# A two-layer hypergraph convolution with a residual norm: the last sample's norm moved to other engines, and new orders of work

## The diff under test

The last sample's norm no longer uses GpSimd. Block 0 is summed by VectorE while it is written, and ScalarE makes the mean, the squared sum, the root, the centred copy and the scaled result. Block 1 keeps statistics on VectorE, takes its root on ScalarE and its reciprocal and scaling on VectorE. Sample 2's root is ScalarE's too, with reciprocal and scaling on VectorE. The last two stores leave from ScalarE's and SyncE's queues. The second bias arrives by its own broadcast load, without its matmul. One cut of w1 and one scaling of edges change engine, one call of Sqrt is made at the start, some counting semaphores become one for each sample, and all four engine lists are reordered.

```diff
+                sp.wait_ge(fin_made[n], B)
+                sp.dma_start(out[n], res[:, n]).then_inc(stored, 16)
+            def store_last(b):
+                sp.wait_ge(last_fin_made[b], 1)
+                sp.dma_start(out[N - 1, :, b], res[:, N - 1, b]).then_inc(stored, 16)
...
+            sp.dma_start(b2_in[:], b1_b2[DH:DH + D].partition_broadcast(P)).then_inc(b2_loaded, 16)
...
-            for n in range(N - 1):
-                sp.wait_ge(fin_made, B * (n + 1))
-                sp.dma_start(out[n], res[:, n]).then_inc(stored, 16)
-            for b in range(B):
-                sp.wait_ge(last_fin_made, b + 1)
-                sp.dma_start(out[N - 1, :, b], res[:, N - 1, b]).then_inc(stored, 16)
+            store(0)
+            store(1)
+            store(2)
+            store_last(1)
...
-            def last_out_rstd(b):
-                pool.wait_ge(mvo_made, tile(N - 1, b))
-                pool.tensor_scalar(var_o[:, N - 1, b:b + 1], mv_o[:, N - 1, b, 1:2], EPS * HALF * HALF, None,
-                                   ALU.add).then_inc(last_varo_made, 1)
-                pool.wait_ge(last_varo_made, b + 1)
-                pool.tensor_tensor(rstd_o[:, N - 1, b:b + 1], var_o[:, N - 1, b:b + 1], minus_half[:, 0:1],
-                                   ALU.pow).then_inc(rstdo_made, 1)
...
+            pool.memset(eps_quarter[:], EPS * HALF * HALF).then_inc(consts_made, 1)
+            pool.wait_ge(consts_made, 7)
             cut_row0(0)
             cut_row0(1)
             cut_w1(0)
-            cut_x(1)
             cut_w1(1)
             cut_row0(2)
+            cut_x(1)
+            cut_row0(3)
             cut_x(2)
-            cut_row0(3)
+            make_skip(0)
+            make_skip(1)
+            cut_x(3)
             widen_beta(0)
-            cut_x(3)
+            make_skip(2)
             widen_beta(1)
-            make_skip(0)
             hidden_rstd(0)
-            make_skip(1)
             cut_y(0, 0)
             cut_y(0, 1)
             hidden_rstd(1)
-            make_skip(2)
-            make_skip(3)
+            hidden_rstd(2)
             cut_y(1, 0)
             cut_y(1, 1)
-            hidden_rstd(2)
             out_rstd(0)
+            make_skip(3)
             out_shift(0)
+            cut_y(2, 0)
             hidden_rstd(3)
-            cut_y(2, 0)
             cut_y(2, 1)
+            out_rstd(1)
             cut_y(3, 0)
-            out_rstd(1)
+            out_shift(1)
             cut_y(3, 1)
-            out_shift(1)
-            out_rstd(2)
-            out_shift(2)
-            last_out_rstd(0)
-            last_out_rstd(1)
...
             def halve_b2():
-                act.wait_ge(b2_spread, 1)
-                act.activation(b2_all[:], o_ps[:, 1], ACT.Copy, scale=HALF).then_inc(b2_halved, 1)
+                act.wait_ge(b2_loaded, 16)
+                act.activation(b2_all[:], b2_in[:], ACT.Copy, scale=HALF).then_inc(b2_halved, 1)
...
+            def last_mean():
+                act.wait_ge(last_sum_made, 1)
+                act.activation(minus_last_mean[:], last_sum[:], ACT.Copy, scale=-1.0 / D).then_inc(last_mean_made, 1)
+            def last_squares():
+                act.wait_ge(last_mean_made, 1)
+                act.activation(last_sq[:], res[:, N - 1, 0], ACT.Square, bias=minus_last_mean[:],
+                               accum_out=last_sq_sum[:]).then_inc(last_sq_made, 1)
+            def centre_last():
+                act.wait_ge(last_mean_made, 1)
+                act.activation(last_sq[:], res[:, N - 1, 0], ACT.Identity,
+                               bias=minus_last_mean[:]).then_inc(last_centred, 1)
+            def last_root(b):
+                act.wait_ge(consts_made, 7)
+                if b == 0:
+                    act.wait_ge(last_sq_made, 1)
+                    act.activation(root_o[:, N - 1, 0:1], last_sq_sum[:], ACT.Sqrt, scale=1.0 / D,
+                                   bias=eps_quarter[:]).then_inc(last_root_made[0], 1)
+                else:
+                    act.wait_ge(mvo_made[N - 1], 1)
+                    act.activation(root_o[:, N - 1, 1:2], mv_o[:, N - 1, 1, 1:2], ACT.Sqrt,
+                                   bias=eps_quarter[:]).then_inc(last_root_made[1], 1)
+            def normalise_last_out(b):
+                assert b == 0
+                act.wait_ge(last_rstd_made[0], 1)
+                act.wait_ge(last_centred, 1)
+                act.activation(res[:, N - 1, 0], last_sq[:], ACT.Copy,
+                               scale=rstd_o[:, N - 1, 0:1]).then_inc(last_fin_made[0], 1)
+            def store_last(b):
+                act.wait_ge(last_fin_made[b], 1)
+                act.dma_start(out[N - 1, :, b], res[:, N - 1, b]).then_inc(stored, 16)
+            def roots(n):
+                act.wait_ge(consts_made, 7)
+                act.wait_ge(mvo_made[n], B)
+                act.activation(root_o[:, n], mv_o[:, n, :, 1], ACT.Sqrt, bias=eps_quarter[:]).then_inc(root_made[n], 1)
...
-            act.dma_start(b_rows[0:1], b1_b2.partition_broadcast(1)).then_inc(b_loaded, 16)
+            act.dma_start(b_rows[0:1], b1_b2[0:DH].partition_broadcast(1)).then_inc(b_loaded, 16)
+            act.wait_ge(consts_made, 1)
+            act.activation(one_root[:], ones[:, 0:1], ACT.Sqrt).then_inc(one_root_made, 1)
             cut_row0(0, 0)
             cut_row0(0, 1)
+            scale_edges_hi(0, 1)
             cut_x(0)
+            scale_edges_lo(0, 1)
+            cut_row0(1)
             cut_s(0, 0)
-            cut_row0(1)
             cut_s(0, 1)
+            keep_b1()
             scale_edges_hi(1, 0)
             scale_edges_hi(1, 1)
-            cut_w1(0)
+            cut_a(0)
             cut_w1(1)
+            cut_row0(2)
...
+            cut_t(3, 1)
             cut_y(2, 0)
             normalise_out(0, 0)
             cut_y(2, 1)
-            cut_t(3, 1)
             cut_y(3, 0)
+            cut_y(3, 1)
             normalise_out(0, 1)
-            cut_y(3, 1)
             normalise_out(1, 0)
             normalise_out(1, 1)
-            normalise_out(2, 0)
-            normalise_out(2, 1)
+            roots(2)
+            last_mean()
+            last_squares()
+            last_root(0)
+            last_root(1)
+            centre_last()
+            normalise_last_out(0)
+            store_last(0)
...
+            def normalise_out(n, b):
+                dve.wait_ge(rstdo_made[n], 1)
+                dve.tensor_scalar(res[:, n, b], res[:, n, b], mv_o[:, n, b, 0:1], rstd_o[:, n, b:b + 1],
+                                  ALU.subtract, ALU.mult).then_inc(fin_made[n], 1)
+            def invert_roots(n):
+                dve.wait_ge(root_made[n], 1)
+                dve.reciprocal(rstd_o[:, n], root_o[:, n]).then_inc(rstdo_made[n], 1)
+            def out_shift(n):
+                dve.wait_ge(rstdo_made[n], 1)
+                dve.scalar_tensor_tensor(out=shift_o[:, n], in0=mv_o[:, n, :, 0], scalar=-1.0, in1=rstd_o[:, n],
+                                         op0=ALU.mult, op1=ALU.mult).then_inc(shift_made[n], 1)
+            def add_up_last_first():
+                n = N - 1
+                dve.wait_ge(skip_made, n + 1)
+                dve.wait_ge(last_o_done[0], 1)
+                dve.scalar_tensor_tensor(out=res[:, n, 0], in0=o_of[n][0], scalar=dn[:, n, 0:1], in1=skip[:, n, 0],
+                                         op0=ALU.mult, op1=ALU.add, accum_out=last_sum[:]).then_inc(last_sum_made, 1)
+            def invert_last_root(b):
+                dve.wait_ge(last_root_made[b], 1)
+                dve.reciprocal(rstd_o[:, N - 1, b:b + 1], root_o[:, N - 1, b:b + 1]).then_inc(last_rstd_made[b], 1)
 
             def normalise_last_out(b):
-                dve.wait_ge(rstdo_made, N + b)
+                assert b == 1
+                dve.wait_ge(last_rstd_made[b], 1)
                 dve.tensor_scalar(res[:, N - 1, b], res[:, N - 1, b], mv_o[:, N - 1, b, 0:1], rstd_o[:, N - 1, b:b + 1],
-                                  ALU.subtract, ALU.mult).then_inc(last_fin_made, 1)
+                                  ALU.subtract, ALU.mult).then_inc(last_fin_made[b], 1)
...
             make_h(0, 0)
             make_h(0, 1)
             invert_counts(0)
-            scale_edges_hi(0, 0)
-            scale_edges_hi(0, 1)
             cut_factor_hi(0)
             cut_factor_lo(0)
+            scale_edges_hi(0, 0)
             scale_edges_lo(0, 0)
-            scale_edges_lo(0, 1)
             cut_x(0)
             make_h(1, 0)
             make_h(1, 1)
+            cut_s(0, 0)
+            cut_s(0, 1)
             invert_counts(1)
             clamp_degrees(0)
             cut_factor_hi(1)
-            cut_s(0, 0)
             invert_degrees(0)
-            cut_s(0, 1)
+            cut_factor_lo(1)
             node_scale(0)
-            cut_factor_lo(1)
             scale_edges_lo(1, 0)
+            cut_w1(0)
             scale_edges_lo(1, 1)
             cut_a(0)
             make_h(2, 0)
```

(283 more changed lines are left out.)

22 lines of the change are left out of this document (8 added, 14 removed).

## The program it belongs to

```python
def hypergraph_conv(x, adj, W, b):
    H = (adj != 0); w = adj[:, 0, :]                  # w: first row of adj
    Dn = 1 / einsum('nce,ne->nc', H, w)               # 0 where the sum is 0
    Be = 1 / H.sum(axis=1)
    m = Be[:, :, None] * einsum('nce,nch->neh', H, x @ W.T)
    return Dn[:, :, None] * einsum('nce,neh->nch', H, m) + b
h = relu(hypergraph_conv(x, adj, W1, b1))             # 512 wide
h = layer_norm(h) * gamma + beta
y = hypergraph_conv(h, adj, W2, b2)                   # 256 wide
out = plain_layernorm(x + (y + x))                    # (v - mean) / sqrt(var + 1e-5)
```

## Baseline

| what | value |
|---|---|
| median of 2 runs | 59.91 us (59.88 to 59.94) |
| profiled execution, its own time | 60.06 us |
| span of its slowest core (core 7) | 58.2 us |
| spans of the other cores | 57.2 to 57.8 us |
| mean granted TensorE clock of core 7 | 0.988 of full speed |
| busy: TensorE, VectorE, ScalarE, GpSimd | 50.3, 43.3, 34.2, 29.6 us |

### Profiler output for the unedited kernel

How to read it: one execution, slowest core, us unless ns; L and a number is a source line. 1 busy time by engine, 2 the same in 40 slices (tenths; PEclk the granted TensorE clock), 3 DMA queues, 4 the chain that set the end, 5 groups by cost and what they waited for, 6 DMA issues and landing times.

```text
span 58.2 us, 1131 instructions; the slowest of 8 cores (57.2 to 58.2 us)
## 1 busy us (share of the span) xinstructions
PE 50.3 (86%) x340; PEld 45.7 (78%) x340; DVE 43.3 (74%) x131; ACT 34.2 (59%) x79; POOL 29.6 (51%) x57
## 2 busy tenths in 40 slices
PE   3999958999999999999999999999999999980000
PEld 3998537978898889989998799999999999850000
DVE  3169479169987999799985979459899887969420
ACT  0573238993839987973295278049979556215700
POOL 4110010899090003900499457996465798687820
PEclk9999999999999999999999999999999999999995
DMA  0793899999995000000000000000000000500463
GB/s 0 182 270 51 208 348 365 280 363 148 92 118 100 17 0 0 0 0 0 0 6 0 0 11 0 0 0 0 0 0 0 0 6 0 180 11 0 180 249 111
DMA packets 2744, 4.80 MB, mean 82 GB/s; under 512 B 305, under 2 KB 817, under 8 KB 2738
## 3 DMA queue, kind: packets, MB, share of 16 engines
q1 hardware_dynamic: 2592, 4.59, 32.1%
q10 hardware_dynamic: 146, 0.13, 0.7%
HBM read 3.67 MB, written 1.05 MB: 81 GB/s over the span
## 4 chain that ended last, share of the span: by engine, by line
PE 61%; DMA 10%; POOL 9%; DVE 8%; issue 4%; SPq 1%; POOLq 1%; ACT 1%; DVEq 0%
PE z_ps L783 20%; PE y_ps L783 12%; DMA adj_in<-adj_t 10%; PE a_ps L783 9%; PE s_ps L783 8%; PE t_ps L877 5%; PE o_ps L783 4%; POOL y_lo L276 3%; POOL rstd_o L283 2%; DVE res L614 1%; DVE HT L517 1%; DVE bn_o L619 1%; DVE S_lo L545 1%; POOLq L29 1%; DVE y_all L605 1%
## 5 line engine op out<-in xcount | busy, mean ns | idle before, releaser
L276 POOL TENSOR_TENSOR y_lo<-y_all,y_hi 128x256 fp32r<-128x256 f32 x8 | 5.9, 740 | 2.5 <-ACT y_hi L423 2.5
L419 ACT ACTIVATE t_hi<-t_ps 128x512 fp32r<-128x512 f32 x6 | 3.6, 599 | 5.8 <-PE t_ps L877 5.8
L581 DVE SCALAR_TENSOR_TENSOR pre<-z_ps,dn,b_all 128x512 f32<-128x512 f32 x8 | 5.8, 744 | 1.2 <-PE z_ps L783 1.2
L253 POOL TENSOR_SCALAR beta_w_wide<-ones,beta_w_col 128x128 f32<-128x128 f32 x2 | 1.2, 625 | 9.2 <-DVE w_in L645 9.2
L789 PE MATMUL o_ps<-ones 128*128 128x128 f32 x22 | 4.8, 402 | 1.0 <-POOL ones L299 1.0
L517 DVE TENSOR_SCALAR_CACHE_REDUCE HT<-adj_in 128x256 fp32r<-128x256 f32 x8 | 3.1, 415 | 2.9 <-DMA adj_in<-adj_t 2.9
L789 PEld LDWEIGHTS o_ps<-ones 128*128 128x128 f32 x22 | 4.4, 305 | 1.0 <-POOL ones L299 1.0
L783 PE MATMUL z_ps<-w1t_hi,a_hi 128*128 128x512 f32 x16 | 5.2, 416 | 0.0
L259 POOL TENSOR_TENSOR skip<-x_in,b_all 128x512 f32<-128x512 f32 x4 | 5.1, 1295 | 0.0
L783 PE MATMUL z_ps<-w1t_lo,a_hi 128*128 128x512 f32 x16 | 5.0, 394 | 0.0
L427 ACT ACTIVATE res<-res,shift_o,rstd_o 128x256 f32<-128x256 f32 x6 | 3.4, 594 | 2.7 <-POOL shift_o L289 2.7
(11 more groups left out here) (122 smaller groups left out, 160.0 us busy)
## 6 DMA issues: line engine op xcount, KB each, us to landing
x_in<-x SPq DMA_DIRECT2D x4, 256.0 KB, 7.5
adj_in<-adj_t SPq DMA_DIRECT2D x3, 256.0 KB, 7.7
out<-res SPq DMA_DIRECT2D x3, 256.0 KB, 2.1
w1t_in<-w1t SPq DMA_DIRECT2D x2, 256.0 KB, 7.1
w_in<-w SPq DMA_DIRECT2D x1, 512.0 KB, 10.5
gamma_all<-gamma SPq DMA_DIRECT2D x1, 256.0 KB, 10.8
beta_all<-beta SPq DMA_DIRECT2D x1, 256.0 KB, 11.6
out<-res SPq DMA_DIRECT2D x2, 128.0 KB, 1.9
```

Of the source, the lines that this page charges most:

```text
L276: pool.tensor_tensor(y_lo[:, n, b], y_all[:, n % RING, b], read(y_hi[:, n, b]), ALU.subtract).then_inc(ylo_made, 1)
L419: act.activation(t_hi[:, n % RING, b], t_of[B * n + b], ACT.Relu).then_inc(thi_made, 1)
L581: dve.scalar_tensor_tensor(out=pre[:, n % RING, b], in0=z_ps[:, b], scalar=dn[:, n, b:b + 1], in1=b1_all[:], op0=ALU.mult, op1=ALU.add).th ...
```

## A guess before measuring

The prediction took TensorE to set the pace from 12 to about 52 us, with other engines bounding start and tail. 59.91 us minus 0.3 (start) and 0.6 (tail) gave 59.0 us, 8 times in 10 between 58.1 and 59.8.

## On the chip

The edit cost 1.4% of the run time.

The changed kernel is slower. The ratio of its time to the time before is 1.0145 (95% interval 1.0099 to 1.0191), where 0.985 was forecast.

What follows compares the result with a forecast made beforehand.

Steps and rivals of the forecast that it cites:

- The new orders in the middle: Between start and tail: the reordered engine lists move only work that TensorE hides; no time term was given for it.
- Start: Until the first hidden layer begins at 12.34 us: second bias's matmul leaves TensorE, half given back; minus 0.3 us.
- Tail: Behind the last sample's sums: last scaling ends at 55.4 us where it had ended at 56.03; minus 0.6 us.
- The step from scaling to end as a constant: From last scaling to the end: the 0.6 us gained at the scaling was counted in full in the total time.
- Sum: Whole kernel: 59.91 us before, minus 0.3 at the start and 0.6 in the tail, gives 59.0 us.
- the rest (-0.9): Start and tail together, without the middle: minus 0.3 and minus 0.6 us.
- The danger I named: Tail roots on ScalarE: an unshared Sqrt table adds two loads, 2.56 us, giving 61.6 us; slower by over 2% had chance 0.07.

## Afterwards

### Why the prediction was wrong

Main cause of the measured outcome: GpSimd now adds the bias to x for samples 0 and 1 (the skip sums) at 17.6 to 20.6 us and cuts the last x behind them, at the moment at which VectorE makes its two gain products (the norm's gain times the second weight) and `be_lo` (the remainder of the last sample's edge factors). These instructions exclude each other: the one issued later ends late. VectorE's three took 1.19, 1.77 and 1.24 us where they had taken 0.69, 0.68 and 0.16. Its first `t_lo` (the remainder of the transposed hidden layer, which must be made before TensorE's next transposes) came at 22.28 us, and TensorE stood still for 1.8 us. The stretch from the first hidden matmul to the last sample's sums grew from 39.8 to 41.75 us. With nothing changed but a wait that holds GpSimd until that `t_lo` is made, the kernel took 58.71 us, 0.9793 of the time before. So in the changed kernel the exclusion costs about 2.1 us, and without it the change would have gained 1.2. With GpSimd's early sums and its earlier cut of the last x alone put into the old kernel, that kernel took 60.78 us, 1.0142 of the time before: the same collision, 0.85 us there. That this equals the 1.0145 of the whole change, a loss and a gain together, is chance.

The Trainium skill names the mechanism on its page "SBUF — State Buffer", section "Who interferes with whom": a VectorE instruction with two SBUF inputs contends with a GpSimd instruction that reads SBUF. The durations above agree with it.

Point by point:

- "The new orders in the middle move work that TensorE hides." This is the step that failed. I counted only the length of each piece and took it as the same wherever it stands. With GpSimd's work moved beside them, the same three VectorE instructions were 2.67 us longer, and TensorE hid only a part of that. The new order also left less room to hide it. Before the change TensorE's second transposes started at 24.91 us; with GpSimd held back they started at 21.25, and `t_lo`, ending at 20.50, was in time; with the change as it was they waited for it until 23.11.
- Start, forecast -0.3 us: the second bias's matmul leaves TensorE, and half of its 0.43 us is given back. The direction was right and the size too small: from the first use of the second sample's adjacency to the first hidden matmul it took 3.97 us instead of 4.53 (medians of the cores), so -0.56 us. I had placed ScalarE's scaling of the second sample's edges 0.8 us later; it started 1.81 us behind the adjacency's first use instead of 1.27, which is 0.54 later (one core each, the slowest). The rest of the gap is not separated.
- Tail, forecast -0.6 us at the last scaling and as much at the end. The last scaling came 1.09 us earlier behind the first of the last sample's sums (2.96 for 4.05 us), but the span then went on 2.58 us instead of 2.20 at the median of the cores and 2.85 instead of 2.17 on the slowest. That leaves -0.7 or -0.4 us. The step from scaling to end as a constant failed. Three stores now leave within 0.8 us of each other (SyncE's last 256 KB store issued by 55.54, the two of 128 KB by 56.12 and 56.35), and on the slowest core those of 128 KB took 2.3 and 2.4 us from issue to landing for 1.9 before (on the others 1.9 to 2.4 for 2.0). That they delay each other would fit, but no run separates it. With the new tail alone in the old kernel the time was 0.9985 of that before (0.9954 to 1.0016): there ScalarE was still scaling sample 1 when the sum was ready and began the mean 0.8 us late, and the last scaling came 3.67 us behind the first sum. So the tail's gain depends on the order ahead of it.
- Sum: start and tail give -1.0 to -1.3 us, and the middle, longer by 1.95 us, turns that into +0.7 to +1.0; the ratio makes it +0.87. The size that I had forecast for the rest (-0.9) is close to what the kernel with GpSimd held back shows, -1.2 us by its ratio of 0.9793. Part of that is luck: the start gave nearly twice its term, and in the tail a scaling that came earlier than forecast (2.96 us behind the first sum, for 3.4) was offset by a longer way to the end.
- The danger I named, table loads around Sqrt, did not come: ScalarE has one ACT_TABLE_LOAD in both kernels, at the start.
- The late last adjacency, which heads the chain of waits after the change, was no cause either: with the load of the second bias moved behind it the ratio was still 1.0108 (1.0046 to 1.017) and TensorE's wait 1.72 us.

### What to carry to other kernels

Before an order moves GpSimd work, lay its timeline beside VectorE's and mark which instructions of VectorE read two tensors from SBUF: here they took turns with GpSimd's, and the loser showed as a longer instruction, not as a wait. Two tensors are not the whole of it: with GpSimd's new order in the old kernel, a VectorE instruction that multiplies one 128x256 tensor by a column took 1.31 us for 0.35. Compare the length of the same instruction in both traces, one by one, before reading the chain of waits. If two such blocks must both run, hold the one with slack: here one added wait on GpSimd was worth 3.5%. And do not read equal totals as equal causes: take out one thing at a time, as a gain and a loss may hide in the same number.

### What the runs showed of the hardware

- The exclusion covers whole instructions and does not care for size. `be_lo`, with two elements for each partition, took 1.24 us instead of 0.15 behind a 128x512 GpSimd subtraction. GpSimd loses too: its 1.29 us sums became 1.74.
- An instruction with a PSUM operand was not touched: `S_lo` kept 0.68 us beside a running sum.
- VectorE's `tensor_scalar` of 128x256 from SBUF to SBUF took 1.31 us instead of 0.35 beside GpSimd, in the kernel with the early sums, though it reads one tensor. The Trainium skill lists `tensor_scalar` on "SBUF — State Buffer" among the operations that can enter a mode with both ports, and this row agrees.
- ScalarE ran Sqrt, Square, Relu, Copy and Identity off one table load of 1.28 us.
